# Feed-forward step: six down products in a row behind every second gate/up group, instead of three behind each

**Profiler page.** The page is one execution under the profiler, slowest core; times in us unless marked ns, Lnnn a source line. Parts: engine busy times, 40 slices in busy tenths (PEclk is TensorE's granted clock), DMA queues, the critical chain, the costliest instruction groups (busy, mean ns, idle before and its releaser), DMA issues.

```text
span 1051.3 us, 16707 instructions
## 1 busy us (share of the span) xinstructions
PE 1027.3 (98%) x5668; PEld 803.4 (76%) x5668; DVE 833.6 (79%) x1550; ACT 519.8 (49%) x895; POOL 229.2 (22%) x193
## 2 busy tenths in 40 slices
PE   6999999999999999999999999999999999999995
PEld 3777787778787877557788888888888888888884
DVE  6575887887788769679978878878888789788787
ACT  4556354425442545465555365374464564653532
POOL 0000202200220012334521321312312313213122
PEclk9999999999999999999999999999999999999998
DMA  9712312322222224344301030030210210200202
GB/s 346 278 58 91 131 61 92 120 74 89 93 79 90 73 72 150 111 170 166 121 1 41 1 131 2 23 110 1 91 40 1 90 40 1 91 1 4 88 1 80
DMA packets 29796, 86.76 MB, mean 83 GB/s; under 512 B 5268, under 2 KB 6804, under 8 KB 24344
## 3 DMA queue, kind: packets, MB, share of 16 engines
q1 hardware_dynamic: 27416, 72.61, 20.4%
q0 software_dynamic: 1008, 7.34, 1.7%
q10 hardware_dynamic: 1296, 5.86, 1.4%
HBM read 63.17 MB, written 22.63 MB: 82 GB/s over the span
## 4 chain that ended last, share of the span: by engine, by line
PE 92%; DVE 4%; issue 2%; DMA 1%; ACT 1%; SPq 0%; DVEq 0%; ACTq 0%
PE bank L116 81%; PE bank L1296 3%; PE bank L1967 1%; PE bank L1144 1%; PE bank L1134 1%; PE bank L1123 1%; PE bank L1336 1%; DMA down_scale<-in_down_scales 1%; DVE acc L1902 1%; PE bank L1224 1%; PE bank L1111 1%; DMA wmod_sb<-in_wmod 1%; DVE h_lo L757 0%; DVE h_hi L756 0%; PE bank L1274 0%
## 5 line engine op out<-in xcount | busy, mean ns | idle before, releaser
L1902 DVE SCALAR_TENSOR_TENSOR acc<-bank,scale,acc 128x512 f32<-128x512 f32 x528 | 368.4, 744 | 93.1 <-PE bank L116 93.1
L116 PE MATMUL bank<-h_hi,gu_w 128*128 128x512 f32 x704 | 281.6, 400 | 1.3 <-DVE acc L1902 1.2
L116 PE MATMUL bank<-h_lo,gu_w 128*128 128x512 f32 x704 | 276.9, 393 | 0.0
L116 PE MATMUL bank<-down_w,hid_hi 128*128 128x512 f32 x704 | 217.6, 390 | 0.2
L1669 POOL TENSOR_TENSOR hid_lo<-gate,hid_hi 128x512 fp32r<-128x512 f32 x87 | 112.7, 1295 | 389.5 <-ACT hid_hi L1739 389.5
L1768 ACT ACTIVATE acc<-bank,scale 128x512 f32<-128x512 f32 x176 | 119.2, 683 | 117.8 <-PE bank L116 117.7
L116 PEld LDWEIGHTS bank<-h_hi,gu_w 128*128 128x128 f32 x704 | 132.0, 187 | 35.7 <-DVE acc L1902 5.3
L116 PEld LDWEIGHTS bank<-down_w,hid_hi 128*128 128x128 f32 x704 | 131.6, 188 | 31.6 <-issue 2.2
L116 PEld LDWEIGHTS bank<-h_lo,gu_w 128*128 128x128 f32 x704 | 132.2, 188 | 30.7 <-issue 0.2
L116 PE MATMUL bank<-down_w,hid_lo 128*128 128x512 f32 x352 | 139.1, 395 | 0.0
L1739 ACT ACTIVATE hid_hi<-gate 128x512 fp32r<-128x512 f32 x87 | 55.1, 633 | 154.0 <-DVE gate L1885 151.5
(11 more groups left out here) (195 smaller groups left out, 1599.4 us busy)
## 6 DMA issues: line engine op xcount, KB each, us to landing
x_in<-x_after_attention SPq DMA_DIRECT2D x8, 1028.0 KB, 4.9
x_in<-in_x SPq DMA_DIRECT2D x8, 1024.0 KB, 5.0
x_res<-x_after_attention SPq DMA_DIRECT2D x7, 1028.0 KB, 6.2
x<-in_x SPq DMA_DIRECT2D x7, 1024.0 KB, 5.4
out<-o_sb POOLq DMA_DIRECT2D x7, 1024.0 KB, 8.8
words<-in_gu_down_words SPq DMA_DIRECT2D x22, 256.0 KB, 2.7
gate_up_values<-words SPq DMA_DIRECT2D x22, 256.0 KB, 2.0
gu_w<-gate_up_values SPq DMA_DIRECT2D x11, 512.0 KB, 8.0
```

Source lines behind the costliest of these rows:

```text
L116: last = nc.tensor.matmul(out, stationary, moving, start=start_first and i == 0, stop=stop_last and i == len(parts) - 1)
L1902: nc.vector.scalar_tensor_tensor(acc[s][u][:], part[(2 * g + u) % 4][:], scale[:, u, f, g:g + 1], acc[s][u][:], ALU.mult, ALU.add).then_in ...
```

**Old kernel.**

| | before |
|---|---|
| time, median of 3 runs | 1052.91 us (1052.22 to 1053.72) |
| profiled execution: time / span | 1052.97 / 1051.3 us |
| TensorE matmul (PE) busy | 1027.3 us, 98% |
| TensorE weight load (PEld) busy | 803.4 us, 76% |
| VectorE (DVE) busy | 833.6 us, 79% |
| ScalarE (ACT) busy | 519.8 us, 49% |
| GpSimd (POOL) busy | 229.2 us, 22% |
| granted TensorE clock, mean | 0.997 |

**Task.**

```python
# x: (4, 1024, 512); inner width I = 1408
x = x + ga * _L0_attn_ref(layernorm(x) * (1 + ca) + sa, ...)
h = layernorm(x) * (1 + cb) + sb
gate_up = einsum('bsh,oh->bso', h, w_gu)      # w_gu: (2*1408, 512), scaled per 128 inputs
gate, up = gate_up[..., :I], gate_up[..., I:]
hid = silu(gate) * up
y = einsum('bsi,hi->bsh', hid, w_down)        # w_down: (512, 1408)
x = x + gb * (y / sqrt(mean(y * y) + 1e-6))
```

**Modification.** Behind groups 0 and 2 no down product is issued any more; behind group 1 come those of t = 0 and 1, behind group 3 those of t = 2 and 3. The transposes keep their place behind group 0 (`i == 0`), and every wait keeps its condition.

```diff
                 for i in range(KC):
                     gate_up(q, f, par, i)
-
-                    if f >= LAG:
-                        if f == LAG:
+                    for t in ((), (0, 1), (), (2, 3))[i]:
+                        if f >= LAG:
+                            if f == LAG:
+                                if first:
+                                    pe.wait_ge(att["o_read"], BATCH * JB * TT + 2)
+                                wait(pe, y_read, (n - 1) * TT + t + 1)
                             if first:
-
-                                pe.wait_ge(att["o_read"], BATCH * JB * TT + 2)
-                            wait(pe, y_read, (n - 1) * TT + i + 1)
-                        if first:
-                            pe.wait_ge(down_ready, f - LAG + 1)
-                        down(q - LAG, f - LAG, slot(par, f - LAG), i)
-                    elif not first:
-                        down(q - LAG, f - LAG + FC, slot(1 - par, f - LAG + FC), i)
+                                pe.wait_ge(down_ready, f - LAG + 1)
+                            down(q - LAG, f - LAG, slot(par, f - LAG), t)
+                        elif not first:
+                            down(q - LAG, f - LAG + FC, slot(1 - par, f - LAG + FC), t)
                     if i == 0 and not last and TURN_AT <= f < TURN_AT + KC:
                         transposes(n + 1, f - TURN_AT, 0)
```

**Outcome.** Slower: a run takes 1.3% more time than it did.

| | before | after |
|---|---|---|
| time, median | 1053.24 us (4 runs) | 1067.03 us (4 runs, 1066.49 to 1067.40) |
| ratio to before, 95% interval | | 1.0131 [1.0119, 1.0144] |
| span of the profiled execution | 1051.3 us | 1065.2 us |

The change makes the kernel 13.8 us slower.

A forecast was written before the change was run, and what follows sets the result against it. The prediction took TensorE to set the feed-forward time, busy for all of 120 us in two windows. It summed 1052.9 + 19.3 - 0.5 = 1071.7 us and forecast 1071.5 us, range 1067 to 1076.

The forecast's parts named there:

- 28 stalls of 0.69 us: Feed-forward tiles 4 to 7: transposes wait for ScalarE's copy of `part[0]` and the load behind it, 706.04 to 706.73; 19.3 us.
- 0.5 us at the end: Kernel's end: the last gate/up group finishes three matmuls, 0.69 us, sooner; credited as 0.5 us.
- a bank is refilled after the same 14 matmuls: Feed-forward banks: the refill distance is unchanged, so VectorE's copies keep their slack; no cost charged.
- The weight load that the prediction put behind the copy: Ahead of held transposes: copy ends 706.48, weight load begins 706.53, first transpose 706.73; counted within the 0.69 us.
- its case without any stall: At the transposes: ScalarE's copy released early enough to find the bank free, 1052.3 us; same 0.03, faster 0.02.

**Why the prediction was right, and which terms were mis-sized.**

The forecast took the loss to be 28 stalls of 0.69 us, less 0.5 us at the end: 18.8 us, to 1071.5 us with a range of 1067 to 1076. Measured are 13.8 us, to 1067.03 us. The cause and the way it works are as predicted; the size of a stall was too large, and not every stall costs its length. That the time is still inside the range, by 0.03 us, is luck.

**The cause of the loss.** The predicted cause, that the transposes reach their PSUM bank before ScalarE has copied it out and TensorE stands still, is shown. With the three down matmuls of t = 0 put back between the group and the transposes, the loss disappears (1053.09 us, ratio 0.9998 [0.9989, 1.0008] to the kernel before), though bunches of six stay in all tiles without transposes. With only the transposes moved ahead of those matmuls in the kernel before, the whole loss appears (1066.96 us against 1053.36). The order of the queue decides: down products that need nothing from the copy wait behind the held transposes. The Trainium skill, "PSUM — Partial Sum Buffer", Engine vs sequencer instructions, says that matmuls start and complete in program order, though a weight load may overlap matmuls in flight; by that rule an independent product cannot fill the hole, and the trace agrees: with the transposes moved ahead, the first of them starts 0.71 us behind the group's last matmul (645.94 us), and the independent down product only behind them (646.35 us).

**That bunching itself is harmless.** The prediction counted no cost for two down products, six matmuls, in a row, since a bank is refilled after the same 14 matmuls. That it costs nothing held: the kernel with the t = 0 matmuls put back keeps most bunches and takes 1053.09 us, against 1053.36 before.

**The size of one stall was too large.** The prediction charged 0.69 us, from the end of the group to the place where the transposes stood before. In the trace of the kernel before it read the first transpose at 706.73, 0.25 us behind the copy's end at 706.48, as the earliest possible start. It was only the transposes' turn, 0.23 us behind the matmul ahead of them; the hand-off itself stands in the same trace, as the transposes' weight load begins at 706.53, 0.05 us behind the copy's end. Once they really wait, most of them start 0.05 to 0.06 us behind the copy's end: the gap ahead of them is 0.71 us instead of 0.23, a stall of 0.48 us. With one matmul between group and transposes the gap behind the group was again 0.71 us, and the time was 1060.82 us, where a hold of 0.69 us would have left 24 stalls of 0.69 - 0.23 = 0.46 us and given 1064.3.

The weight load that the prediction put behind the copy is no extra time either: after the change the load is recorded from 712.34 and the first transpose from 712.35. The Trainium skill, "TensorE: Matmul & The Clock Gate", Architectural detail, says that a matmul can begin before its weight load completes; the trace agrees, with 0.01 us between the two starts where one of these loads takes 0.14 us.

To the 0.48 us come 0.06 us that the prediction did not have: transposes that follow a wait hold the next group for 0.41 us instead of 0.35. A tile with transposes grows from 6.91 to 7.45 us, 0.54 us.

**Block 0 was counted in full and loses little.** Four of the 28 stalls lie in the first block of tokens, where the down weights are still being unpacked. The windows of that stretch (busy us and instructions of PE, PEld, DVE, ACT, POOL; clock; DMA share; GB/s), before and then after:

```profile
471.00:506.00 35.00, 34.28 (x148) 25.15 (x147) 32.62 (x60) 19.74 (x34) 18.56 (x15) 1.00 0.39 137
```

```profile
471.00:506.00 35.00, 32.77 (x146) 24.95 (x145) 32.63 (x60) 19.67 (x34) 18.61 (x15) 1.00 0.40 136
```

VectorE is busy for 32.6 of 35 us in both, and TensorE waits for it already before. From the waits of the same stretch, before and then after:

```profile
PEld bank L116 <- DVE acc L1902: 3.1, 7, 0.9
```

```profile
PEld bank L116 <- DVE acc L1902: 2.1, 3, 0.9
```

The new stalls take the place of waits that were there. The fourth transposes of the block and the first of the next block, before and then after:

```profile
502.19 0.60 PE L1967 MATMUL bank<-const_sb,xn 128*128 128x128 f32 x4
554.27 0.60 PE L1967 MATMUL bank<-const_sb,xn 128*128 128x128 f32 x4
```

```profile
502.20 0.65 PE L1967 MATMUL bank<-const_sb,xn 128*128 128x128 f32 x4 [0.32 <-ACT acc L1768]
554.83 0.65 PE L1967 MATMUL bank<-const_sb,xn 128*128 128x128 f32 x4 [0.32 <-ACT acc L1768]
```

The first transposes of the next block start 0.56 us later and stand 0.71 instead of 0.91 us behind their group, so the group is 0.56 + 0.20 = 0.76 us late there, where four stalls make 4 x 0.54 = 2.16. With the transposes moved ahead in the kernel before, the same four stalls cost less still: that trace is 1.87 us late at the first group of block 0 and 1.94 us at this one, so the block lost 0.07 us. Why the change loses more there than that kernel is not shown. All this is read from traces; no run changed block 0 alone.

**Two small terms.** In four of the blocks the first of the four stalls is 0.08 us longer, 0.3 us in all. One of them after:

```profile
629.04 0.69 ACT L1768 ACTIVATE acc<-bank,scale 128x512 f32<-128x512 f32 x1 [0.40 <-PE bank L116]
```

```profile
629.87 0.65 PE L1967 MATMUL bank<-const_sb,xn 128*128 128x128 f32 x4 [0.40 <-ACT acc L1768]
```

The copy starts 0.03 us ahead of its group's last matmul (629.07), as in the other tiles, and ends at 629.73, but the first transpose starts 0.14 us behind it instead of 0.05 to 0.06. These are the blocks that the kernel runs in a loop, and these transposes also wait for the block's normalized input, which was written by 628.64 us; why they start later is not shown. At the end, from the last gate/up matmul to the last down product, 30 matmuls take 6.80 us where 27 took 6.36: with 0.69 us for the three more, 0.25 us are gained. The prediction credited 0.5 us.

The sum from the two traces, beside the prediction's:

| term | predicted us | traces us |
|---|---|---|
| 24 stalls of blocks 1 to 6 | 24 x 0.69 = 16.56 | 24 x 0.54 = 12.96 |
| block 0 | 4 x 0.69 = 2.76 | 0.76 |
| longer first stall in four blocks | 0 | 0.3 |
| end | -0.5 | -0.25 |
| sum | 18.8 | 13.8 |

The spans differ by 1065.2 - 1051.3 = 13.9 us and the medians by 13.8 us. Two slips of 0.1 to 0.2 us in the prediction change nothing: its sum is 1071.7 and its last line 1071.5 us, and its case without any stall would be 1052.9 - 0.5 = 1052.4, not 1052.3 us.

**What to carry to other kernels.**

An instruction that refills a buffer needs other work ahead of it in its own queue for as long as the buffer's reader takes; here that was 0.71 us behind the last producer, about three matmuls, and taking those three away cost 0.54 us in each tile where TensorE set the pace. When independent work is bunched, look for small instructions that stay behind and relied on it as a spacer. To size a wait that did not exist before, start from the end of the work that releases it plus a hand-off seen elsewhere in the trace, not from the place where the waiting instruction used to stand; and count only the places where the stalled engine sets the pace.

**What the runs showed of the hardware that was not expected.**

From ScalarE's recorded end to the first held transpose on TensorE are 0.05 to 0.06 us, in three kernels alike, but for the first transposes of four blocks, where it is 0.13 to 0.14 us. The weight load of the held transpose is recorded at most 0.01 us ahead of it, so it neither ran early in the hole nor added to it. Four transposes behind such a wait take 0.41 us to the next matmul, 0.06 us more than four that follow a matmul directly (0.35 us). A standstill of half a microsecond in every tile with transposes left the granted clock at 1.00 in the windows shown.
